# Two-layer graph transformer: expert slots gathered and results scattered by token, and the last stage's norm, sums and weights in smaller groups

## Chip, cores and metric

The kernel runs on one core of one Trainium2 chip. The metric is the device time of one execution in microseconds (us), here the median of three runs. A core has TensorE (PE, matrix products), VectorE (DVE), ScalarE (ACT), GpSimd (POOL) and SyncE (SP), each with its own instruction stream; they meet only at semaphores. SP, ACT and POOL also issue DMA transfers.

## The reference

1250 tokens of 512 features go through two layers; each adds, to the residual x, a graph part, an attention part and a feed-forward part, with a layer norm ahead. What the change touches:

```python
xn = _layernorm(x)
x = x + gnn0(xn) + linear_attention0(xn)
x = x + ffn0(_layernorm(x))        # 8 experts, top 2:
#   scores = softmax(xf @ gate_w + gate_b); top_w, top_i = top_k(scores, 2), top_w normalised
#   for e: out += combine[:, e] * (gelu(xf @ w1[e] + b1[e]) @ w2[e] + b2[e])
xn = _layernorm(x)
x = x + gcn1(xn, t_emb) + flow_attention1(xn)
x = x + ffn1(_layernorm(x))        # one expert of 16 for all tokens:
#   scores = softmax(mean_over_tokens(xn) @ Wg + bg); idx = argmax; y = gate * (xn @ We[idx] + be[idx])
```

## The kernel before, in words

The tokens lie in 10 tiles of 125 partitions (`x_res`). The program is a row of blocks; in a block every engine has its own list of instructions, and no engine begins the next block before all have ended this one.

**Stages.** First the adjacency counts and the first norm (25 windows in which VectorE writes one-hot tiles and TensorE multiplies them), then layer 0's graph and attention parts, ending in normed rows `rows1` and the gate's logits; then the gate block; then the expert block; then layer 1's block of results (the "results block"), its hops, its attention, and the last block of all.

**Slots.** Each token goes to two experts. An expert's tokens are packed into slots of 128 rows, with at least one slot each; the number of slots is known only at run time (here 24). Before, slots live in device memory: `slots_x` holds the inputs, `slots_y` the results. SP fills `slots_x` with zeros in the first stage (L351, L355). In the gate block VectorE finds, for each token and choice, the row `place_i` (L931); POOL then writes the normed rows there with 20 indirect DMAs (10 tiles by 2 choices, L946), reads the table of slot counts into registers (`read_table`, L820, 16 loads; every engine does so), and waits for all writes before the block can end.

**Expert loop.** For each expert and slot g, TensorE makes the hidden columns (`hid_p`, L1036), turns the next slot's rows into columns (`turn`, L1018) and makes the second product (L1045) from high and low parts; ACT takes the Gelu (L1066) and, per expert, the high part of w2 (`w2_high`, L1054); VectorE splits the hidden values (L1085, L1087), copies the turned slot (L1090) and adds the bias into `y_sb` (L1093); POOL takes the low part of w2 (`w2_low`, L980) and issues the weight loads of the expert after the next (L828 to L831), two buffers for weights. SP loads slot g+1 into `slot_r` (L1005) and stores `y_sb` to `slots_y` (L1007).

**Results block.** POOL gathers each token's two results from `slots_y` by `place_i` (20 indirect DMAs into 4 buffers, L1138); VectorE adds them with the weights `choice` (L1152), takes statistics, and norms five tiles at a time; TensorE turns them and multiplies (L1177). Between the two halves VectorE also makes the time embedding and bias rows (L1161 to L1164).

**Last stage.** While the attention's last batches run, VectorE adds tile i of the output product (`out_tile`, L1583) and takes statistics; the norm is applied in two halves (tiles 0 to 4, 5 to 9), turned by TensorE through one bank of PSUM (`norm_turn`, bank 7) and copied to columns by ACT (L199). A block of its own then loads the gate's weights (L1647). In the last block VectorE sums all 1250 columns (L1694), the expert is picked (L1713), SP loads its weights and bias (L1655, L1656), ACT and VectorE split them (L1688, L1720), and TensorE multiplies tile by tile (L1676).

## Time and profile before

| | us |
|---|---|
| runs (3), median | 1263.16 |
| runs, lowest and highest | 1262.92 and 1272.64 |
| the profiled execution, its own time | 1256.42 |
| its span on the core | 1254.5 |
| busy: PE, PEld (weight loads) | 1053.5, 755.6 |
| busy: DVE, ACT, POOL | 578.5, 269.2, 171.6 |

The span is what the profiler records of one execution; the 1.9 us around it are launch and end. The profiled execution is 6.74 us under the median of the runs. PE is busy 84% of the span as a mean over stages; where it idles for long is what matters here. In the rows further down a timeline row gives the start, the length, the engine, the line, the operation with its output and inputs, how many instructions were merged, and in brackets how long the engine was idle before and what released it.

### The profile page before, as it was taken

The page shows a single profiled execution, that of the slowest core. Times are in us where ns is not written, and L with a number is a line of the kernel's source. Part 1 is how long each engine was busy: PE and PEld are TensorE (multiplying, and loading weights), DVE is VectorE, ACT ScalarE, POOL GpSimd, SP SyncE. Part 2 cuts the span into 40 slices and gives each one's busy share as a digit, 9 for nine tenths or more (in the row PEclk, how much of TensorE's full clock was granted, in tenths as well). Part 3 has the DMA queues.
Part 4 walks back from the last instruction along what each step waited for, and adds up shares of the span by engine and source line. Part 5 has one row for each costly group of instructions (what it writes and reads, how often), then busy time and mean ns, then how long its engine had stood idle before and what let it go on. Part 6 is the DMA issues. An engine that isn't in the chain of part 4 may idle for free. (4 is left out here: it accounts for less than half of the span.)

```text
span 1254.5 us, 15894 instructions
## 1 busy us (share of the span) xinstructions
PE 1053.5 (84%) x5373; PEld 755.6 (60%) x5373; DVE 578.5 (46%) x1472; ACT 269.2 (21%) x582; POOL 171.6 (14%) x155
## 2 busy tenths in 40 slices
PE   1799999999999505999999999717899989899828
PEld 0355558744444205989988989613577866666526
DVE  4887760135443502554535545365441034845554
ACT  0232230111000103432332333102201122312230
POOL 0000103000000073340412415142000000000000
PEclk9799999999999757999999999958999997989959
DMA  8500012000000355163145145254001000000012
GB/s 273 214 1 1 1 61 93 2 1 0 1 0 1 142 140 185 52 235 124 55 162 185 49 169 187 69 152 150 1 2 34 1 1 1 1 1 2 1 43 82
DMA packets 41311, 90.11 MB, mean 72 GB/s; under 512 B 10379, under 2 KB 11460, under 8 KB 41246
## 3 DMA queue, kind: packets, MB, share of 16 engines
q1 hardware_dynamic: 23970, 49.64, 11.3%
q0 software_dynamic: 15968, 37.05, 9.1%
q10 hardware_dynamic: 1308, 2.56, 0.8%
q8 instruction: 40, 0.66, 0.2%
q14 instruction: 25, 0.20, 0.1%
HBM read 65.79 MB, written 23.41 MB: 71 GB/s over the span
## 5 line engine op out<-in xcount | busy, mean ns | idle before, releaser
L1036 PEld LDWEIGHTS bank<-slot_c,w_sb 128*128 128x128 f32 x1536 | 177.3, 194 | 3.0 <-DVE slot_c L1075 1.2
L1036 PE MATMUL bank<-slot_c,w_sb 128*128 128x128 f32 x1536 | 177.6, 277 | 0.8 <-DVE slot_c L1075 0.8
L1066 ACT ACTIVATE hid<-bank,b_sb 128x128 f32<-128x128 f32 x192 | 70.5, 367 | 203.1 <-PE bank L1036 202.9
L980 POOL TENSOR_TENSOR w_lo<-w_sb,w_hi 128x512 fp32r<-128x512 f32 x64 | 79.9, 1280 | 217.5 <-ACT w_hi L1054 217.5
L1085 DVE CAST hid_hi<-hid 128x128 fp32r<-128x128 f32 x192 | 62.3, 325 | 54.6 <-ACT hid L1066 54.6
L1045 PE MATMUL bank<-w_hi,hid_hi 128*128 128x512 f32 x192 | 77.2, 402 | 0.0
L1045 PE MATMUL bank<-w_lo,hid_hi 128*128 128x512 f32 x192 | 75.1, 391 | 0.0
L1045 PE MATMUL bank<-w_hi,hid_lo 128*128 128x512 f32 x192 | 74.8, 389 | 0.0
L242 PE MATMUL bank<-w_kv,xn_c 128*125 128x512 f32 x160 | 73.0, 599 | 0.0
L1323 PE MATMUL bank<-xn_c,qi 128*128 128x250 f32 x320 | 69.4, 380 | 2.8 <-PEq L1228 2.8
L1323 PEld LDWEIGHTS bank<-xn_c,qi 128*128 128x128 f32 x320 | 61.6, 193 | 10.7 <-issue 3.2
L1087 DVE TENSOR_TENSOR hid_lo<-hid,hid_hi 128x128 fp32r<-128x128 f32 x192 | 63.9, 333 | 6.6
L1093 DVE TENSOR_TENSOR y_sb<-bank,b_sb 128x512 f32<-128x512 f32 x24 | 16.6, 691 | 105.5 <-PE bank L1045 105.5
L503 PE MATMUL bank<-hot_pair,hot_src 125*125 125x500 bf16 x175 | 50.9, 409 | 13.0 <-DVE hot_pair L441 13.0
L1018 PE MATMUL bank<-ident,slot_r 128*128 128x128 f32 x100 | 15.9, 283 | 52.9 <-DMA slot_r<-slots_x 52.9
L441 DVE TENSOR_SCALAR hot_pair<-iota,pair 125x500 bf16<-125x500 f16 x175 | 59.5, 340 | 0.0
L946 POOL DMA_INDIRECT slots_x<-rows,place_i x20 | 24.0, 1198 | 232.9 <-DVE place_i L931 227.1
L440 DVE TENSOR_SCALAR hot_src<-iota,src_lo 125x125 bf16<-125x125 f16 x175 | 46.1, 264 | 17.5 <-issue 9.5
L503 PEld LDWEIGHTS bank<-hot_pair,hot_src 125*125 125x125 bf16 x175 | 24.1, 140 | 38.5 <-DVE hot_pair L441 21.1
L242 PEld LDWEIGHTS bank<-w_kv,xn_c 128*125 128x125 f32 x160 | 28.4, 188 | 29.8 <-issue 29.0
L1054 ACT CAST w_hi<-w_sb 128x512 fp32r<-128x512 f32 x64 | 34.0, 617 | 49.6 <-PEq L850 49.6
L1018 PEld LDWEIGHTS bank<-ident,slot_r 128*128 128x128 f32 x100 | 11.7, 145 | 54.4 <-DMA slot_r<-slots_x 54.4
(302 smaller groups left out, 1791.3 us busy)
## 6 DMA issues: line engine op xcount, KB each, us to landing
w_sb<-in_L_ffn_w POOLq DMA_DIRECT2D x12, 2048.0 KB, 11.1
w_sb<-in_L_ffn_w SPq DMA_DIRECT2D x4, 2048.0 KB, 10.4
slots_x<-zeros SPq DMA_DIRECT2D x14, 512.0 KB, 5.6
slot_r<-slots_x SPq DMA_DIRECT2D x25, 256.0 KB, 2.8
slots_y<-y_sb SPq DMA_DIRECT2D x24, 256.0 KB, 2.0
out_x<-x_res SPq DMA_DIRECT2D x10, 250.0 KB
x_res<-in_x ACTq DMA_DIRECT2D x2, 1120.0 KB
w_kv<-in_L_mix_w_qkv SPq DMA_DIRECT2D x1, 2048.0 KB, 8.3
```

Source lines behind the costliest of these rows:

```text
L242: ins = nc.tensor.matmul(out, xn_c[:, b, i * TP:(i + 1) * TP], w_kv[:, b, g * D:(g + 1) * D], start=b == 0, stop=b == KB - 1)
L440: V.tensor_scalar(hot_src[:, k], iota[0:TP, 0:TP], src_lo[:, bass.ds(first + k, 1)], None, ALU.is_equal)
L441: V.tensor_scalar(hot_pair[:, k], iota[0:TP, :], 512.0 * w, pair[:, bass.ds(first + k, 1)], ALU.add, ALU.is_equal).then_inc(s_hot, 1)
L503: nc.tensor.matmul(bank[0:TP, w % 2, 0:WC], hot_src[:, k], hot_pair[:, k], start=k == 0, stop=False, skip_group_check=True).then_inc(s_use ...
L980: nc.gpsimd.tensor_tensor(w2_lo[:, e % 2, f], w2_sb[:, e % 2, f], w2_hi[:, e % 2, f].bitcast(F32), ALU.subtract).then_inc(s_wlo, 1)
L1036: ins = nc.tensor.matmul(hid_p[:, f % 4], w1_sb[:, q, b, f * P:(f + 1) * P], slot_c[:, b], start=b == 0, stop=b == KB - 1)
L1045: ins = nc.tensor.matmul(y_p, left[:, f], right[:, q, f], start=f == 0 and k == 0, stop=f == FB - 1 and k == 2)
L1054: nc.scalar.copy(w2_hi[:, e % 2, f], w2_sb[:, e % 2, f]).then_inc(s_whi, 1)
L1066: nc.scalar.activation(hid[:, f], hid_p[:, f % 4], ACT.Gelu, bias=b1_sb[:, q, f:f + 1]).then_inc(s_gelu, 1)
L1085: nc.vector.tensor_copy(hid_hi[:, f], hid[:, f]).then_inc(s_hhi, 1)
L1087: nc.vector.tensor_tensor(hid_lo[:, f], hid[:, f], hid_hi[:, f].bitcast(F32), ALU.subtract).then_inc(s_hlo, 1)
L1323: ins = nc.tensor.matmul(banks3(h % 2)[:, c, 0:CW], wqk1[:, b, h * P:(h + 1) * P], xn_c[:, b, c * CW:(c + 1) * CW], start=b == 0, stop=b = ...
```

## The change

**Slots by gather, results by scatter.** `slots_x` and `slots_y` go, and with them the zero fill and its buffer. SP stores `rows1` in token order to `rows_d` (four DMAs at the end of layer 0's attention block, each half when its rows are normed). In the gate block VectorE and TensorE invert the places: one-hot tiles of slot number and of row in the slot, 20 small products summed in one bank, and from these for every slot row the token (`gather_i`) and the row of the result (`scatter_i`). POOL then gathers a slot's 128 rows straight into `slot_r`, slot by slot, and scatters `y_sb` to `rows_y` (first choices in rows 0 to 1249, second choices behind them), waiting for each scatter to land (`s_sc`). SP issues the weight loads, VectorE takes `w2_low`. At the loop's end SP and ACT load the results of the two choices back in five groups of tiles each, inside the expert block. The results block has no POOL work; the time embedding and bias rows move behind the second half.

```diff
+                    for c in range(2):
+                        sp.wait_ge(s_normed, NT + (c + 1) * HALF)
+                        ...
+                            sp.dma_start(rows_d.rearrange("(t p) d -> p t d", p=TP)[rows, tiles], rows1[rows, tiles]).then_inc(s_rows, 16)
...
+                        pe.wait_ge(s_part, 1)
+                        for n in range(2 * NT):
+                            pe.wait_ge(s_spot, n // NT + 1)
+                            ins = nc.tensor.matmul(bank[:, 3, 0:2 * SUBS], hot_spot[:, n], hot_id[:, n].rearrange("p m s -> p (m s)"),
+                                                   start=n == 0, stop=n == 2 * NT - 1)
...
+                        chain(V.tensor_tensor(hot_part[:], ..., ALU.is_equal))
+                        V.tensor_scalar(hot_id[:, :, 1], hot_part[:], smallc[0:TP, 2:3], None, ALU.mult)
+                        V.tensor_tensor(hot_id[:, :, 0], ...).then_inc(s_part, 1)
+                        for c in range(2):
+                            V.tensor_tensor(hot_spot[:, c * NT:(c + 1) * NT], ..., ALU.is_equal).then_inc(s_spot, 1)
+                        dve.wait_ge(s_inv_t, 1)
+                        ...
+                        V.scalar_tensor_tensor(gather_i[:], token[:], 0.0, wrap[:], ALU.max, ALU.add).then_inc(s_ids, 1)
...
-                        pool.wait_ge(s_pl, 1)
-                        for i in range(NT):
-                            for c in range(2):
-                                pool.indirect_dma_start(out=slots_x, ...).then_inc(s_sc, 16)
+                        pool.wait_ge(s_ids, 1)
+                        nc.gpsimd.tensor_copy(gather_now[:], gather_i[:, 0:1]).then_inc(s_now, 1)
+                        pool.wait_ge(s_now, 1)
+                        pool.wait_ge(s_rows, 64)
+                        gather(pool)
                         tables["pool"] = read_table(pool)
-                        pool.wait_ge(s_sc, 16 * 2 * NT)
...
+                            with pool.Fori(0, count) as i:
+                                ...
+                                pool.wait_ge(s_xt, g + 2)
+                                nc.gpsimd.tensor_copy(gather_now[:], gather_i[:, bass.ds(g + 2, 1)]).then_inc(s_now, 1)
+                                ...
+                                gather(pool)
+                                ...
+                                pool.wait_ge(s_ye, g + 2)
+                                pool.indirect_dma_start(out=rows_y, ..., in_=y_sb[:], in_offset=None).then_inc(s_ys, 16)
+                                pool.wait_ge(s_ys, g * 16 + 16)
+                                pool.sem_inc(s_sc, 1)
...
-                                dve.wait_ge(s_yst, 16 * g + 16)
+                                dve.wait_ge(s_sc, g + 1)
                                 nc.vector.tensor_tensor(y_sb[:], y_p, b2_sb[:, q], ALU.add).then_inc(s_ye, 1)
+                            if e + 1 < E0:
+                                w2_low(e + 1)
```

**The last stage.** The norm of the last stage goes in groups of 5, 3 and 2 tiles; the turns from tile 6 on use two banks; the column sums go in three parts, two of them ahead of the last block; the gate's weights are loaded in the results block, and the block that loaded them is gone; the picked weights come in four pieces on two queues, and the bias no longer holds up the split.

```diff
+LAST_NORMS = ((0, 5), (5, 8), (8, 10))
+SUMMED = ((0, 2), (2, 8), (8, 10))
...
-            behind = 1 if which == 3 else 2
+            behind = 1 if which == 3 and i <= 6 else 2
...
-                        return {6: (0, 1), 7: (2,), 8: (3,), 9: (4,)}.get(i, ())
+                        return {6: (0, 1), 7: (2, 3), 8: (4, 5), 9: (6, 7)}.get(i, ())
...
-                        return {7: (0, 1), 8: (2,), 9: (3,)}.get(i, ())
+                        return {7: (0, 1), 8: (2, 3), 9: (4, 5)}.get(i, ())
...
-                        for tok in token_halves:
-                            nc.scalar.copy(xh_c[:, :, tok], xn_c[:, :, tok]).then_inc(s_xh, 1)
+                        nc.scalar.copy(xh_c[:, :, token_halves[0]], ...)
                         act.wait_ge(s_e1, 1)
                         nc.scalar.activation(eg[:], lg[:], ACT.Exp, ...)
-                        act.wait_ge(s_we, 32)
+                        load_picked(act, 1)
+                        nc.scalar.copy(xh_c[:, :, token_halves[1]], ...)
```

Where the instructions now stand, at three places. GpSimd in the gate block and at the expert block's head, before (`rows_66` are the normed rows) and then now:

```order
L940 UNCONDITIONAL_BRANCH
L946 DMA slots_x<-rows_66,place_i 3584x512 x20
L820 TENSOR_LOAD table_i
L820 ISA x2
L821 TENSOR_LOAD table_i
```

```order
L985 UNCONDITIONAL_BRANCH
L989 COPY gather_now<-gather_i 128x1
L825 DMA slot_r<-rows_d,gather_now 128x512
L831 TENSOR_LOAD table_i
L831 ISA x2
L832 TENSOR_LOAD table_i
```

One gather of 128 rows stands ahead of the 16 table loads where 20 writes stood.

VectorE at the border of two experts, now: the last operations of one expert's loop, the new low parts (`w_lo`, eight of them), and the first of the next expert's loop:

```order
L1149 COPY slot_c<-bank 128x512
L1151 REGISTER_ALU
L1152 TENSOR_TENSOR y_sb<-bank,b_sb 128x512
L1140 REGISTER_ALU
L1140 COMPARE_AND_BRANCH
L1128 TENSOR_TENSOR w_lo<-w_sb,w_hi 128x512 x8
L1140 UNCONDITIONAL_BRANCH
L1140 ISA
L1144 CAST hid_hi<-hid 128x128
L1146 TENSOR_TENSOR hid_lo<-hid,hid_hi 128x128
```

Before, these eight stood on GpSimd; now the next expert's first hidden values wait behind them on VectorE.

VectorE behind tile 9 of the output product, now (`adj` is the room that the normed rows use, `mean_part` the sums):

```order
L167 TENSOR_SCALAR rs_var<-moments 125x2
L188 TENSOR_SCALAR adj<-x_res,moments,rstd 125x512 x2
L148 RECIPROCAL rstd<-rs_root 125x2
L149 TENSOR_TENSOR rs_tmp<-rstd 125x2
L150 TENSOR_TENSOR rs_tmp<-rs_tmp,rs_var 125x2
L151 TENSOR_SCALAR rs_tmp<-rs_tmp 125x2
L152 TENSOR_TENSOR rstd<-rstd,rs_tmp 125x2
L188 TENSOR_SCALAR adj<-x_res,moments,rstd 125x512 x2
L1640 TENSOR_REDUCE mean_part<-xn_c 128x4 x2
```

Four rows are normed behind tile 9 where six were, and two of the three sums stand there ahead of the block's end.

## Rows read from the trace of the kernel before

**Rows 1.** Windows: ends, length, each engine's busy time, PE clock, DMA share, GB/s

```profile
450.00:475.00 25.00, 0.00 (x0) 0.00 (x0) 0.00 (x0) 0.00 (x0) 16.68 (x15) 0.50 0.69 173
```

**Rows 2.** Timeline, TensorE's first turn: start, length, what, [idle before, releaser]

```profile
482.31 1.12 PE L1018 MATMUL bank<-ident,slot_r 128*128 128x128 f32 x4 [47.95 <-DMA slot_r<-slots_x]
```

**Rows 3.** Timeline, GpSimd, first and last of 20 indirect writes

```profile
441.19 1.38 POOL L946 DMA_INDIRECT slots_x<-rows,place_i  x1 [227.14 <-DVE place_i L931]
...
469.76 1.19 POOL L946 DMA_INDIRECT slots_x<-rows,place_i  x1 [0.30 <-issue]
```

**Rows 4.** Timeline, SyncE's queue, load of slot 0

```profile
478.71 0.34 SPq L997 DMA_DIRECT2D slot_r<-slots_x  x1
```

**Rows 5.** Chain of waits: start, length, piece; a register load on SyncE

```profile
1209.00 0.45 SPq L1654
```

**Rows 6.** Timeline, VectorE, last operation of the gate stage

```profile
440.69 0.17 DVE L931 CAST place_i<-slot_row 125x20 uint32<-125x20 f32 x1
```

**Rows 7.** View of the tile got: landing of the 20 indirect gathers

```profile
DMA to landing us min/median/max: 5.4/5.8/11.3
```

**Rows 8.** Waits, 494 to 812: who <- whom, total us, times, longest

```profile
PE bank L1018 <- DMA slot_r<-slots_x: 4.9, 6, 1.7
```

**Rows 9.** Timelines, TensorE and VectorE in the expert loop

```profile
500.18 7.30 PE L1036 MATMUL bank<-slot_c,w_sb 128*128 128x128 f32 x64
...
527.81 1.32 DVE L1085 CAST hid_hi<-hid 128x128 fp32r<-128x128 f32 x1 [0.50 <-ACT hid L1066]
...
540.88 0.23 DVE L1085 CAST hid_hi<-hid 128x128 fp32r<-128x128 f32 x1 [0.50 <-ACT hid L1066]
```

**Rows 10.** Timelines, VectorE and TensorE, loop's end to layer 1's first turns

```profile
806.89 0.69 DVE L1093 TENSOR_TENSOR y_sb<-bank,b_sb 128x512 f32<-128x512 f32 x1 [4.47 <-PE bank L1045]
810.31 0.17 DVE L1145 TENSOR_SCALAR rs_var<-deg 125x10 f32<-125x10 f32 x1 [2.73 <-PEq L974]
...
821.62 0.75 DVE L1152 SCALAR_TENSOR_TENSOR x_res<-got,choice,x_res 125x512 f32<-125x512 f32 x1 [8.79 <-DMA got<-slots_y,place_i]
...
844.56 1.53 DVE L1152 SCALAR_TENSOR_TENSOR x_res<-got,choice,x_res 125x512 f32<-125x512 f32 x2
...
861.85 0.17 DVE L159 TENSOR_SCALAR rs_var<-moments 125x5 f32<-125x5 f32 x1
...
841.15 4.75 PE L193 MATMUL bank<-ident,xn_rows 125*128 125x125 f32 x20 [34.40 <-DVE xn_rows L180]
...
863.92 1.09 PE L193 MATMUL bank<-ident,xn_rows 125*128 125x125 f32 x4 [7.02 <-DVE xn_rows L180]
```

**Rows 11.** Timelines, VectorE and ScalarE, last norm to last product

```profile
1183.93 0.69 DVE L1583 TENSOR_TENSOR x_res<-x_res,bank 125x512 f32<-125x512 f32 x1 [4.33 <-PE bank L1549]
...
1187.15 2.37 DVE L180 TENSOR_SCALAR adj<-x_res,moments,rstd 125x512 f32<-125x512 f32 x5
1197.91 5.36 DVE L1694 TENSOR_REDUCE mean_c<-xn_c 128x4 f32<-128x5000 f32 x1 [8.39 <-PEq L1644]
...
1208.83 0.14 DVE L1713 CAST pick_i<-sc 1x1 int32<-1x1 f32 x1
1208.90 5.41 DVE L1716 TENSOR_TENSOR xl_c<-xn_c,xh_c 128x2500 fp32r<-128x2500 f32 x2
1217.91 2.50 DVE L1720 TENSOR_TENSOR we_lo<-w_e,we_hi 128x512 fp32r<-128x512 f32 x4 [3.60 <-ACT we_hi L1688]
...
1195.74 0.58 ACT L199 COPY xn_c<-bank 128x500 f32<-128x500 f32 x1 [1.25 <-PE bank L193]
1197.89 4.46 ACT L1683 CAST xh_c<-xn_c 128x2500 fp32r<-128x2500 f32 x2 [1.57 <-PEq L1644]
...
1217.19 2.18 ACT L1688 CAST we_hi<-w_e 128x512 fp32r<-128x512 f32 x4 [9.86 <-DMA b_e<-in_L_ffn_be]
```

**Rows 12.** Timelines, SyncE's queue and VectorE during the zero fill

```profile
23.71 15.60 SPq L351 DMA_DIRECT2D slots_x<-zeros  x14
...
46.06 0.26 DVE L440 TENSOR_SCALAR hot_src<-iota,src_lo 125x125 bf16<-125x125 f16 x1 [1.61 <-issue]
```

More of the change, by code:

```diff
@@ L171, in norm_rstd @@
         def norm_rstd(dve, chain, which, c):
[L172 removed]
+            tiles = norm_tiles(which, c)
             dve.wait_ge(s_sqrt, 2 * which + c + 1)
@@ L183, in turn_bank @@
         def turn_bank(which, i):
-            return (7, 2)[i % 2] if which == 0 else 7 if which == 3 else (6 if which == 1 else 0) + i % 2
+            return (7, 2)[i % 2] if which == 0 else (7, 5)[i >= 6 and i % 2] if which == 3 else (6 if which == 1 else 0) + i % 2
         def norm_turn(pe, which, i, rows):
@@ new lines, in _ @@
+                        pool.sem_inc(s_sc, 1)
+                        pool.wait_ge(s_xt, 1)
+                        pool.wait_ge(s_ids, 2)
+                        nc.gpsimd.tensor_copy(gather_now[:], gather_i[:, 1:2]).then_inc(s_now, 1)
+                        pool.wait_ge(s_now, 2)
+                        gather(pool)
+                        for e in range(E0):
+                            count, base = table[e]
+                            with pool.Fori(0, count) as i:
+                                g = nc.s_assert_within(base + i, 0, SLOTS - 2, skip_runtime_bounds_check_because=(
+                                    "the experts' slots number SLOTS - 1 at most, as their sizes sum to 2 N"))
+                                pool.wait_ge(s_xt, g + 2)
+                                nc.gpsimd.tensor_copy(gather_now[:], gather_i[:, bass.ds(g + 2, 1)]).then_inc(s_now, 1)
+                                pool.wait_ge(s_now, g * 2 + 3)
+                                pool.sem_inc(s_passed, 1)
+                                gather(pool)
+                                nc.gpsimd.tensor_copy(scatter_now[:], scatter_i[:, bass.ds(g, 1)]).then_inc(s_now, 1)
+                                pool.wait_ge(s_now, g * 2 + 4)
+                                pool.wait_ge(s_ye, g + 2)
+                                pool.sem_inc(s_passed, 1)
+                                pool.indirect_dma_start(
+                                    out=rows_y, out_offset=bass.IndirectOffsetOnAxis(ap=scatter_now[:, 0:1], axis=0),
+                                    in_=y_sb[:], in_offset=None).then_inc(s_ys, 16)
+                                pool.wait_ge(s_ys, g * 16 + 16)
+                                pool.sem_inc(s_sc, 1)
@@ L1603, in _ @@
                             out_tile(i)
-                        norm_rstd(dve, chain, 3, 1)
-                        for i in range(HALF, NT):
+                        norm_rstd(dve, chain, 3, 2)
+                        for i in range(8, NT):
                             norm_row(dve, 3, i, norm_rows)
+                        column_sums(1)
+                        column_sums(2)
                     @block.scalar
```

291 lines of the change are left out of this document (161 added, 130 removed).

## The prediction

> **What bounds the kernel now.** I read the windows first, then the timelines where TensorE (PE) idles, then the waits of the expert loop. From 450 to 475 us only POOL works, and the PE clock stands at 0.50, the 1.2 GHz level [rows 1]. PE's first turn of the expert stage comes after 47.95 us of idling [rows 2]: VectorE is done at 440.86 [rows 6], then POOL issues 20 indirect writes until 470.95 [rows 3], and the next block begins near 478.7 [rows 4]. The 7.7 us between are mostly the 16 table loads, if each is 0.45 [rows 5]: 7.2. At the other end of the loop PE idles 34.40 us and then 7.02 [rows 10] while results are gathered. The third gap is the last stage, from tile 9's add at 1183.93 to the split of the picked weights at 1217.19 [rows 11]. Between the first two gaps the loop is bound by PE: a slot takes 13.07 us (540.88 less 527.81 [rows 9]), and PE waits for slots only 4.9 us in all [rows 8]. So there are three gaps to win in, and a loop that can be spoiled.
>
> **The gate block.** Twenty issues go, one gather comes, and the inversion comes ahead of it. VectorE adds four operations over 20 columns (0.17 and a gap each [rows 6]: 0.8), three over 580 and two over 1280 columns (0.69 for 512 [rows 10]: 2.3 and 3.4) and four small ones behind the products (0.8). No row shows the 20 small bf16 products: they cost nothing or, at a turn's 1.12 for four [rows 2], 5.6, half of it beside VectorE's second large tile; I take 1.5, nearer to nothing as they stream 58 columns. Sum 8.8: the ids are there at 449.7. With a copy and an issue (0.2 and 1.38 [rows 3]) POOL is free at 451.3 instead of 470.95. The table loads follow in both, so the block ends 19.7 us earlier, near 459.0 (15 to 22 with both ends of the products and of the large tiles). VectorE still computes the weights (1.3) before its own loads, so it ends no later. Slot 0 lands 5.8 after issue [rows 7], 455.7, before the block starts; so the turn need not wait the 3.6 us from load to turn (482.31 less 478.71 [rows 2, 4]), less 0.2: 3.4. Together 23.1. Next in line are the first expert's low parts, now on VectorE: 8 x 0.63 [rows 11] = 5.0 beside the 7.30 of hidden products [rows 9].
>
> **The loop.** SP's load of slot g+1 stood in its queue behind the store of slot g-1, so it went out about 7.3 us before its turn; with a weight load in the way that was too short six times. Now POOL issues the gather right after the previous turn: 12.4 us ahead (13.07 less a turn). It needs 5.8, and 0.6 for wake-up and ids. The 4.9 us go. The scatter is issued after `y_sb` and waited for: POOL's round is 6.5 (turn, product, add: 13.07 less 7.30, plus 0.69) and 6.2, so it is back before the next turn, barely. SP's stores and loads leave its queue to the weights. The 64 low parts move to VectorE: 5.0 per expert, behind the last add. VectorE is then 5.7 behind the product's end (0.69 and 5.0), and the first hidden pair is ready at about 6.3; PE asks for it at 7.9 (7.30 and a turn), and from there needs one per 0.65 while VectorE takes about 0.55. So it is covered, by 1.6 us; without the cover it costs up to 64 x 0.63 = 40. POOL's own w_lo made VectorE's cast 1.32 instead of 0.23 [rows 9]; that goes too. Gain 4.9.
>
> At this place the Trainium skill warns ("SBUF — State Buffer", section "SBUF: two separate sides"): a VectorE copy or cast in a two-port mode locks GpSimd out while it writes descriptors, so indirect DMAs look blocked. No row before shows the two together in the loop; by that rule at most the eight casts of a slot, 8 x 0.23 = 1.9, are added to a landing, which leaves it under the bound below and only raises the chance of the late gathers.
>
> **The results.** The add ends at 807.58 [rows 10]; scatter 5.8 and wake-ups 0.4: 813.8. SP and ACT issue ten loads each, at 0.34 [rows 4] and some gap 4.0: 817.8; hand-over 0.4: 818.2. Then the root of the degrees, 821.62 less 8.79 less 810.31 = 2.5 [rows 10]: VectorE is ready at 820.7, no earlier than its first add before (821.62). But nothing holds it up from there: 5.1 MB are asked for from 813.8 on, and the fill issued 7.3 MB in 15.6 us [rows 12], so all is there by about 828. A tile takes two adds (1.53) and statistics (0.69 and 0.2): 2.4. Five: 832.7; root and rows (2.07 from variance to first turn [rows 10], of it 1.6 before the rows, rows 2.37 [rows 11]): 836.7; five more: 848.7 instead of 861.85. PE's first turn comes at 834.8, and its five turns and three products lasted 15.75 before (841.15 to 863.92 less 7.02), so it is done at 850.5 as the sixth turn falls due at 850.8. Gain 13.1. The time and bias rows, now behind the second half, cost ACT some 2 us; PE has a turn, a product and free banks to cover it, else 2 us.
>
> The skill's fit for a GpSimd DMA ("DMA: Bandwidth & Descriptors", section "Anatomy of one DMA — SWDGE (gpsimd) path") is 2.0 us plus size over 436 GB/s, 2.6 here; with it this sum would be 3 us better. The trace has 5.4 to 11.3 for the gather [rows 7], which stands.
>
> **The last stage** [rows 11]. Two tiles instead of one are turned in bank 7 ahead of tile 9's product; such a step is 1.83 (0.58 and 1.25), and 1.4 of it delays: tile 9's add at 1185.3. Tiles 4 and 5 take two steps, 1188.8; tiles 6 to 9 have two banks, 0.9 each: 1192.4. The sum over tiles 2 to 7 is 3000 of 5000 columns, 3.2 from 1190.5, the last 1.1: 1194.8; hand-over, now without the block of loads, 0.5: 1195.3. The large sum was from 1197.91 to 1203.3, with one operation more behind; now 0.3. So the means start 7.9 us earlier, the pick (one operation less) 8.1, at 1200.9. ACT reads the register and issues (1.7), casts the second half (4.46/2 = 2.2): 1204.8; VectorE's second half (5.41/2 = 2.7): 1207.5; the first low part (0.63) 1208.1 instead of 1218.5. The weights then have 5 us from issue, against 8.2 from pick to cast with the bias before. Gain 10.4 (7 to 12: if the pieces take the old 8.2, 7). The tiles behind it keep PE's pace.
>
> **The zero fill.** It moved nothing that anyone waits for, but VectorE stood 1.61 without a releaser in it [rows 12]; three windows of counts lie in that stretch and PE waits for VectorE there. Between 0 and 5; I take 2.
>
> **Sum.** 23.1 + 4.9 + 13.1 + 10.4 + 2.0 = 53.5. The profiled execution of 1256.42 (span 1254.5) would come to 1202.9; the median of the runs lies 6.74 above it, so 1263.16 - 53.5 = 1209.7.
>
> **Rivals.** (a) Late gathers at the borders: in six of them a weight load of 4 MB goes with scatter and gather. If both land at 11.3 [rows 7], the gather is there 0.2 + 11.3 + 0.6 + 11.3 = 23.4 after the add's start; its turn is due two hidden products, a turn and a product later, 20.4: 3.0 x 6 = 18, so 1228. For it: the maximum was taken under a weight load. Against: it was the first of four in a queue. (b) VectorE is not covered at the borders: 40 less, 1250. Against: 1.6 us of cover; for: the cover hangs on 0.55 a pair. (c) Slower: POOL's single chain becomes the loop's bound. From one turn to the one after the next runs turn, product, add, scatter, gather: 7.5 + 2L, against 26.1 for two slots; it decides from L = 9.3, and the kernel loses from 9.3 + 48.6/24 = 11.3 on, the worst landing seen. With L = 11.8 it adds 60 and takes back 4.9: 1275. For: 48 indirect DMAs now lie on the loop's own path; against: the median 5.8, and nothing else loads for most slots.
>
> **How the numbers follow.** Forecast 0.70; beyond it on the good side (fill 5, cheap products, below 1197) 0.05 of that. (a), whole or in part, 0.17; (b) 0.06; (c) 0.04; small remainder to the same side as (b), 0.03. The range 1197 to 1228 takes in the ends of the gate block (15 to 22), of the fill and the split, and (a). A measurement of this kernel tells about 1% from no change, 12.6 us: forecast and (a) are faster, (b) lies on the edge; faster 0.93, same 0.03, slower 0.04.
>
> **What would show it.** PE's first turn of the expert stage near 459 rather than 482; 24 slot periods of 13.1 with no wait at the turn; POOL's indirect DMAs landing in about 6 us in the loop; tile adds in the results block 2.4 apart without a DMA wait; the means about 1.5 us rather than 7 behind the last copy. I am wrong if turns wait for slots, if hidden products at a border wait for VectorE, or if the gate block ends later than 463.

## The result, and the profile after

The changed kernel takes 1209.78 us (median of 4 runs, 1209.18 to 1216.85), the kernel before beside it 1263.72 (1262.92 to 1272.64); the ratio is 0.957, with an interval of 0.9515 to 0.9626: faster, by 47 to 61 us. The forecast was 1209.7. That the two agree to a tenth is partly luck, as the sections below show: of the five terms one was twice what came (13.1 against 6.2), one half of it (2.0 against 4.2), and the profiled executions moved by 46.1 us only, not by 53.5.

The profiled execution of the changed kernel took 1210.23 us; its span is 1208.4 at a mean clock of 0.936, before 1254.5 at 0.919. I read the spans by landmarks, each found in a timeline of both:

| landmark | before | after | earlier by | of it new |
|---|---|---|---|---|
| PE's first turn of the expert stage | 482.31 | 455.04 | 27.3 | 27.3 |
| VectorE's last result add of the loop | 806.89 | 773.87 | 33.0 | 5.7 |
| last w_g product of the results block | 891.6 | 852.4 | 39.2 | 6.2 |
| first select product of layer 1's attention | 1035.40 | 996.39 | 39.0 | -0.2 |
| second swap product, at the end of that stretch | 1054.05 | 1022.89 | 31.2 | -7.8 |
| tile 8's add in the last stage | 1177.54 | 1142.70 | 34.8 | 3.6 |
| first low part of the picked weights | 1217.91 | 1172.08 | 45.8 | 11.0 |
| end of the span | 1254.5 | 1208.4 | 46.1 | 0.3 |

The last column is what the stretch from the landmark above adds.

**The gate block.** Timelines of VectorE, GpSimd and TensorE; they answer to [rows 1 to 4, 6]:

```profile
435.97 0.17 DVE L950 TENSOR_SCALAR part_no<-slot_row 125x20 f32<-125x20 f32 x1
...
443.03 0.19 DVE L968 SCALAR_TENSOR_TENSOR gather_i<-token,wrap 128x29 uint32<-128x29 f32 x1
...
444.31 0.17 DVE L976 TENSOR_TENSOR choice<-r,sm 125x10 f32<-125x10 f32 x1
...
444.08 1.14 POOL L825 DMA_INDIRECT slot_r<-rows_d,gather_now  x1 [0.58 <-POOL gather_now L989]
...
440.36 0.64 PE L888 MATMUL bank<-hot_id,hot_spot 125*128 125x58 bf16 x10 [10.71 <-DVE hot_spot L961]
441.67 0.67 PE L888 MATMUL bank<-hot_id,hot_spot 125*128 125x58 bf16 x10 [0.67 <-DVE hot_spot L961]
455.04 1.09 PE L1069 MATMUL bank<-ident,slot_r 128*128 128x128 f32 x4 [12.70 <-PEq L867]
```

The 20 issues of [rows 3] are one. The inversion runs from 435.97 to 443.22, and the small products are ten in 0.64 us and ten in 0.67. But the turn still comes 9.8 us behind POOL's issue and 10.6 behind VectorE's last operation, with no busy engine between: there the table is read. Register loads are left out of a timeline, but the view of their line in the program has them (shortest, median, longest ns; first and last start). VectorE's are the last to end; PE's last one starts at 451.5, POOL's at 452.7:

```profile
L832 DVEq TENSOR_LOAD <-table_i x8: 298/302/312, 445.1 to 454.1; - x8
```

**The loop.** The view of the tiles `slot_r` and `rows_y`, landings of the gathers and then of the scatters:

```profile
DMA to landing us min/median/max: 3.2/3.5/6.6
...
DMA to landing us min/median/max: 2.7/2.8/8.1
```

The waits from 455 to 776 (who <- whom, total, times, longest):

```profile
POOL rows_y L1044 <- DVE y_sb L1152: 98.5, 23, 4.9
POOL gather_now L1036 <- PE bank L1069: 96.3, 18, 10.2
...
POOL gather_now L1036 <- DMA rows_y<-y_sb,scatter_now: 42.7, 6, 7.4
```

The six waits of PE's turn for a slot [rows 8] are gone; PE waits for nothing there but 0.8 us for the first slot's columns. VectorE's last two result adds start at 760.80 and 773.87: 13.07 apart, as [rows 9] had it. A gather lands in 3.5 us and a scatter in 2.8, not in the 5.8 of [rows 7]. The last row is six of the borders between two experts: there POOL waits up to 7.4 us for a scatter, while 4 MB of weights are under way.

**The results block.** VectorE, TensorE and SyncE's queue; the counterpart of [rows 10]:

```profile
773.87 0.69 DVE L1152 TENSOR_TENSOR y_sb<-bank,b_sb 128x512 f32<-128x512 f32 x1 [4.46 <-PE bank L1096]
...
787.16 1.54 DVE L1207 SCALAR_TENSOR_TENSOR x_res<-got,choice,x_res 125x512 f32<-125x512 f32 x2
...
789.56 1.51 DVE L1207 SCALAR_TENSOR_TENSOR x_res<-got,choice,x_res 125x512 f32<-125x512 f32 x2
...
801.23 3.44 PE L201 MATMUL bank<-ident,xn_rows 125*128 125x125 f32 x16 [27.48 <-DVE xn_rows L188]
804.91 0.62 PE L201 MATMUL bank<-ident,xn_rows 125*128 125x125 f32 x4 [0.24 <-ACT xn_c L207]
814.59 12.18 PE L1231 MATMUL bank<-w_g,xn_c 128*125 128x512 f32 x24 [9.06 <-DMA bias<-in_L_mix_b_out]
...
784.54 0.41 SPq L1272 DMA_DIRECT2D w_g<-in_L_gnn_W  x1
...
800.35 4.05 SPq L1276 DMA_DIRECT2D bias<-in_L_mix_b_out  x1
```

The adds are 2.40 apart (787.16, 789.56) with no wait for a DMA, as forecast. But PE, done with its five turns at 805.5, stands 9.06 us until 814.59, and the releaser is the load of a bias row that was issued at 800.35 and took the queue 4.05 us to accept. Windows of the stretch (PE, PEld, DVE, ACT, POOL busy; clock; DMA share; GB/s):

```profile
785.00:790.00 5.00, 0.00 (x0) 0.00 (x0) 3.63 (x10) 1.05 (x2) 0.00 (x0) 0.50 1.07 244
...
805.00:810.00 5.00, 0.53 (x4) 0.30 (x4) 4.76 (x10) 0.86 (x2) 0.00 (x0) 0.76 0.49 180
...
815.00:820.00 5.00, 5.00 (x9) 2.02 (x9) 4.52 (x15) 0.21 (x1) 0.00 (x0) 0.71 1.01 406
```

All 16 DMA engines are full (a share of 1.07) at some 245 GB/s while the results come in; the loads of w_g, the time weights and the three bias rows were issued behind them. From 805 on the engines are half busy (0.49), so the last rows are not late for want of room alone; why the last one landed some 10 us behind its acceptance no run shows. The load that runs at 815 moves 406 GB/s.

**The last stage.** VectorE and ScalarE; the counterpart of [rows 11]:

```profile
1150.47 0.69 DVE L1644 TENSOR_TENSOR x_res<-x_res,bank 125x512 f32<-125x512 f32 x1 [3.15 <-PE bank L1605]
...
1155.03 4.37 DVE L1640 TENSOR_REDUCE mean_part<-xn_c 128x4 f32<-128x3000 f32 x2
1159.70 0.17 DVE L1765 TENSOR_REDUCE mean_c<-mean_part 128x4 f32<-128x12 f32 x1 [0.30 <-PEq L1554]
...
1165.03 0.14 DVE L1782 CAST pick_i<-sc 1x1 int32<-1x1 f32 x1
...
1172.08 2.49 DVE L1788 TENSOR_TENSOR we_lo<-w_e,we_hi 128x512 fp32r<-128x512 f32 x4
...
1155.39 1.06 ACT L207 COPY xn_c<-bank 128x500 f32<-128x500 f32 x2 [0.69 <-PE bank L201]
...
1170.98 2.18 ACT L1759 CAST we_hi<-w_e 128x512 fp32r<-128x512 f32 x4 [1.62 <-DMA w_e<-in_L_ffn_We]
```

From tile 9's add to the first low part it is 21.6 us, before 34.0 (1217.91 less 1183.93). Tile 9's add itself stands 7.77 behind tile 8's (1150.47 less 1142.70), before 6.39: the two further turns delay it by 1.4. Net 11.0.

**The clock.** In the stretch of layer 1's attention in which PE multiplies by the select matrix, after (windows, columns as above):

```profile
1000.00:1010.00 10.00, 10.00 (x28) 7.63 (x28) 4.56 (x8) 0.93 (x2) 0.00 (x0) 0.50 0.01 2
```

PE is busy throughout and is granted 0.50, the 1.2 GHz level, as in the next 10 us; the change edits none of these products. It costs 7.8 us against the kernel before, and in the second such stretch the kernel before was at the lower level for a while and this one is not: 3.6 back.

### The profile page after: what moved, and what is told of

Read it like the earlier page. It is cut to its first block and busy times, and to the rows that moved or that the text cites. A ratio compares the mean times of both kernels' runs of the same rounds, so it can differ in the third digit from the quotient of the medians.

```text
span 1208.4 us, 16056 instructions
## 1 busy us (share of the span) xinstructions
PE 1053.0 (87%) x5393; PEld 758.0 (63%) x5393; DVE 599.3 (50%) x1557; ACT 269.4 (22%) x583; POOL 87.1 (7%) x126
## 5 line engine op out<-in xcount | busy, mean ns | idle before, releaser
L1144 DVE CAST hid_hi<-hid 128x128 fp32r<-128x128 f32 x192 | 46.0, 240 | 45.0 <-ACT hid L1117 43.1
L1379 PEld LDWEIGHTS bank<-xn_c,qi 128*128 128x128 f32 x320 | 61.6, 193 | 10.6 <-issue 3.2
L1146 DVE TENSOR_TENSOR hid_lo<-hid,hid_hi 128x128 fp32r<-128x128 f32 x192 | 57.0, 297 | 6.6
L1389 PE MATMUL bank<-xn_c,adj 128*128 128x250 f32 x160 | 44.8, 434 | 1.6 <-ACT adj L1454 1.6
L497 PEld LDWEIGHTS bank<-hot_pair,hot_src 125*125 125x125 bf16 x175 | 24.2, 141 | 35.1 <-DVE hot_pair L435 18.8
L1231 PE MATMUL bank<-w_g,xn_c 128*125 128x512 f32 x80 | 37.0, 615 | 9.1 <-DMA bias<-in_L_mix_b_out 9.1
L1299 PE MATMUL bank<-xw_hi,adj 125*125 125x512 f32 x100 | 40.3, 403 | 1.1 <-DVE x_res L1318 1.1
L632 PE MATMUL bank<-adj,xn_lo 125*128 125x500 f32 (+1 forms) x120 | 41.1, 357 | 0.0
L1096 PEld LDWEIGHTS bank<-w_lo,hid_hi 128*128 128x128 f32 x192 | 36.0, 188 | 8.1
```

The lines of the kernel that those rows point to most:

```text
L497: nc.tensor.matmul(bank[0:TP, w % 2, 0:WC], hot_src[:, k], hot_pair[:, k], start=k == 0, stop=False, skip_group_check=True).then_inc(s_use ...
L632: ins = nc.tensor.matmul(bank[:, n % 2, 0:w], cast(part[0:TP, s, feats]), adjacency[:, s, a:a + w], start=s == 0 and k == 0, stop=s == NT ...
L1096: ins = nc.tensor.matmul(y_p, left[:, f], right[:, q, f], start=f == 0 and k == 0, stop=f == FB - 1 and k == 2)
L1144: nc.vector.tensor_copy(hid_hi[:, f], hid[:, f]).then_inc(s_hhi, 1)
L1146: nc.vector.tensor_tensor(hid_lo[:, f], hid[:, f], hid_hi[:, f].bitcast(F32), ALU.subtract).then_inc(s_hlo, 1)
L1379: ins = nc.tensor.matmul(banks3(h % 2)[:, c, 0:CW], wqk1[:, b, h * P:(h + 1) * P], xn_c[:, b, c * CW:(c + 1) * CW], start=b == 0, stop=b = ...
```

## The experiments

A, B, C and D are the theories that stand in the quoted text ahead of each result. They are judged by the timelines first. Medians of different series are set side by side in places; the kernel before itself had medians from 1260.2 to 1264.1 us in them, so a difference of some 4 us between two such medians says nothing by itself.

**e1, e2: each change alone.** e1 is the kernel before with the last stage's edits, e2 the changed kernel with the last stage as before. The halves are those of the two diffs above; for e2, for instance:

```diff
-LAST_NORMS = ((0, 5), (5, 8), (8, 10))
-SUMMED = ((0, 2), (2, 8), (8, 10))
...
-            wg = sb("wg", [P, KB, E1], scope=layer1)
+                wg = sb("wg", [P, KB, E1], scope=scope)
```

> The kernel before with the last stage's change alone. Theory A (the terms add, and the last stage is worth what the traces show behind tile 9's add: 34.6 us from that add to the first low part of the picked weights before, 21.6 after, so 13.0): median 1263.7 - 13 = 1251, and the 21.6 is seen again. The forecast's term of 10.4 gives 1253. Theory B (part of the 13 is lent by the other change, through the clock or through the order of loads): less than 9 us, 1255 or more, and more than 25 us from the add to the low part.

> The changed kernel with its last stage as before, so the slots' change alone. Theory A (terms add): 1209.8 + 13 = 1223; PE's first turn of the expert stage near 455, the loop end near 775, PE's first product of the results block 9 us behind its turns, as in the changed kernel. Theory B (they share a gain): below 1219. On the stretch of layer 1 in which the profile of the changed kernel shows the clock at 0.50 for some 25 us, theory C (it comes with every run of this form) sees it again; theory D (chance of one execution) sees 1.00 there and a span some 8 us shorter.

e1: 1248.25 us (1246.76 to 1250.42), 12.1 under the 1260.35 of the kernel before beside it, ratio 0.9895 (0.9841 to 0.9949). e2: 1230.06 (1222.31 to 1232.28), ratio 0.9755 (0.9701 to 0.9808). VectorE's timeline in e1, tile 9's add and the low parts:

```profile
1188.70 0.69 DVE L1599 TENSOR_TENSOR x_res<-x_res,bank 125x512 f32<-125x512 f32 x1 [3.14 <-PE bank L1560]
...
1210.10 2.49 DVE L1743 TENSOR_TENSOR we_lo<-w_e,we_hi 128x512 fp32r<-128x512 f32 x4
```

The same in e2:

```profile
1148.92 0.69 DVE L1628 TENSOR_TENSOR x_res<-x_res,bank 125x512 f32<-125x512 f32 x1 [4.33 <-PE bank L1594]
...
1182.91 2.50 DVE L1765 TENSOR_TENSOR we_lo<-w_e,we_hi 128x512 fp32r<-128x512 f32 x4 [3.16 <-ACT we_hi L1733]
```

From tile 9's add: 21.4 with the new last stage, 34.0 with the old one. The last stage's gain is its own (A). The two medians' gains, 12.1 and 30.3, sum to 42.4, where 1260.35 less the 1209.78 of the changed kernel is 50.6; with intervals of 7 us each that neither shows nor excludes a shared part. The profiled executions show none: e2's first low part stands 10.8 us behind that of the changed kernel (1182.91 less 1172.08), near the 11.0 of the table. The clock's stretch is at 0.50 throughout in both (26.5 us from the first select product to the swap product, against 18.65 in the kernel before), as theory C said, and for e1 it cannot come from the slots.

**e3: the zero fill put back.**

> The changed kernel with the 18 loads of zeros of the kernel before put back into the first stage (to two arrays that nothing reads). Theory A (the transfers hold up the engines' instructions in the first stage): VectorE's idle time without a releaser ahead of the one-hot tiles grows from 5.1 to about 8.7 us up to 110 us, the gate block and PE's first turn come 4.0 to 4.5 later (459.3), median 1214. The forecast's term: 2 us, 1211.8. Theory B (the fill cost nothing, and the 4.5 came from something else that left with the change): the first turn stays within 0.5 of 455.0.

```diff
+                    for c in range(SLOTS // 2):
+                        sp.dma_start(fill[:, c * width:(c + 1) * width], zeros[:]).then_inc(s_zfill, 16)
+                    ...
+                    sp.wait_ge(s_zfill, 16 * ((2 * SLOTS - SLOTS_SURE) // 2))
```

VectorE's groups up to 110 us, after, the one-hot tiles (behind the bar: busy, mean ns, idle before and on whom):

```profile
L434 DVE TENSOR_SCALAR hot_src<-iota,src_lo 125x125 bf16<-125x125 f16 x98 | 25.6, 261 | 5.9 <-issue 5.1 <-PE bank L497 0.8
```

The same group in e3:

```profile
L449 DVE TENSOR_SCALAR hot_src<-iota,src_lo 125x125 bf16<-125x125 f16 x98 | 25.4, 259 | 9.5 <-issue 8.6 <-PE bank L512 0.8
```

And PE's first turn in e3:

```profile
459.27 1.09 PE L1084 MATMUL bank<-ident,slot_r 128*128 128x128 f32 x4 [12.69 <-PEq L882]
```

The idle time without a releaser goes from 5.1 to 8.6, and the first turn from 455.04 to 459.27: 4.2, as A said. What holds VectorE up there no run shows. The median moves only from 1209.78 to 1210.96, the profiled span by 1.4. In the results block PE still waits for the same bias row, and its first product there is 3.2 later, not 4.2; the rest went before the select products, where the clock of one execution differs by as much. So the fill is worth 4.2 at the turn, and what of it reaches the end is less than the runs tell apart.

**e4: a wait on w_g alone.**

> The changed kernel in which PE waits for w_g alone (a semaphore of its own) ahead of the first product of the results block, not for all six loads of that block. Theory A (w_g is there in time, the bias rows behind the results are what is late): the first product follows the fourth turn at once, near 805.6 instead of 814.6, the hops begin 8 to 9 us earlier, median 1201.5. Theory B (w_g itself lands behind the 5 MB of results): the first product not before 811, median 1206 or more. Theory C (ACT's copies, which wait for the bias sum at 820.5, stop PE after its fourth product): the first product early, but the hops gain less than 4 us.

```diff
-                        pe.wait_ge(s_wg, 96)
+                        pe.wait_ge(s_wgx, 16)
...
-                        sp.dma_start(w_g[:], blocks(t["L1_gnn_W"])).then_inc(s_wg, 16)
+                        sp.dma_start(w_g[:], blocks(t["L1_gnn_W"])).then_inc(s_wgx, 16)
```

The view of the tile `w_g` (shortest, median and longest ns; first and last start):

```profile
L1231 PE MATMUL bank<-w_g,xn_c x80: 591/592/665, 805.0 to 842.5; 128*125 128x512 f32 x80
```

The w_g products run from 805.0 to 842.5 instead of 814.6 to 852.4, and the median is 1200.47 (1199.31 to 1210.28), ratio 0.9538 (0.9473 to 0.9604), 9.3 under the changed kernel (60 under the kernel before beside it, where the changed kernel was 54 under its own): A, by the products. w_g was there; PE waited for bias rows that only VectorE needs, and that later. ACT's copies, which wait for the bias sum, did not stop it (not C).

**e5: POOL reads its table first.**

> The changed kernel with POOL's 16 table loads ahead of its first gather (the table is ready at 434.4, the gather's ids at 443.2), so that they lie in a wait and no longer behind the gather. Theory A (the forecast's: POOL's loads behind its last issue end the gate block, 445.2 to 455.0): the next block begins at about 452 or earlier, where VectorE's loads end (444.5 and 16 by 0.45), median 3 us or more under 1209.8. Theory B (VectorE, which reads the table last of all behind the weights, ends the block at 455.0): PE's first turn stays at 455.0 within 0.3, median unchanged.

```diff
+                        tables["pool"] = read_table(pool)
                         pool.wait_ge(s_ids, 1)
                         ...
                         gather(pool)
-                        tables["pool"] = read_table(pool)
```

The first turn of the profiled execution stands 10.7 behind VectorE's last operation (446.17 to 456.9), after 10.7 (444.31 to 455.04); the median is 1208.09, ratio 0.9579 (0.9563 to 0.9595). B: with POOL out of the way VectorE's loads, begun behind the weights, still end the block (its last one starts at 456.0, PE's at 453.4).

**e6: each scatter three times.**

> The changed kernel with each slot's results scattered three times, one after the other, each waited for. Theory A (with the landings that the trace shows, 2.8 for the scatter and 3.5 for the gather, POOL's chain is 7.5 + 3.5 + 3 x 2.9 = 19.7 of the 26.1 that two slots have, and VectorE's next add comes 13.07 after the last, 9.5 after which the third scatter has landed): slot period stays 13.07, median within 3 us of 1209.8. Theory B (the forecast's landing of 5.8, by which the chain would be 7.5 + 4 x 5.8 = 30.7): 2.3 us per slot, 55 in all, median 1265. Theory C (quiet slots stand it, the six borders, where a scatter took 8.1, don't): 3 to 15 us per border, 1228 to 1300.

```diff
-                                pool.indirect_dma_start(out=rows_y, ...).then_inc(s_ys, 16)
-                                pool.wait_ge(s_ys, g * 16 + 16)
+                                for k in range(3):
+                                    pool.indirect_dma_start(out=rows_y, ...).then_inc(s_ys, 16)
+                                    pool.wait_ge(s_ys, g * 48 + 16 * (k + 1))
```

1273.45 (1272.57 to 1274.11), ratio 1.0104 (1.0087 to 1.0121). Timelines of POOL around one border, and of PE's turn there:

```profile
504.16 1.22 POOL L1045 DMA_INDIRECT rows_y<-y_sb,scatter_now  x1 [0.82 <-POOL scatter_now L1040]
512.65 0.97 POOL L1045 DMA_INDIRECT rows_y<-y_sb,scatter_now  x1 [7.27 <-DMA rows_y<-y_sb,scatter_now]
519.38 0.97 POOL L1045 DMA_INDIRECT rows_y<-y_sb,scatter_now  x1 [5.75 <-DMA rows_y<-y_sb,scatter_now]
522.69 0.18 POOL L1036 COPY gather_now<-gather_i 128x1 uint32 x1 [2.34 <-DMA rows_y<-y_sb,scatter_now]
...
527.01 1.11 PE L1071 MATMUL bank<-ident,slot_r 128*128 128x128 f32 x4 [4.89 <-DMA slot_r<-rows_d,gather_now]
```

VectorE's adds are 13.07 to 14.1 apart in slots without a weight load and 20.8 to 22.0 at six borders (501.41 and 522.24 here). The median alone would fit B as well; the spacing of the adds does not. For the quiet slots A holds, nearly: three scatters at 3.5 from issue to issue just reach POOL's bound. At a border the first two take 8.5 and 6.7, and some 8 us are lost: C. The chain through POOL is a real bound at borders; with one scatter of at most 8.1 it is not reached.

**e7: the low parts of w2 on POOL again.**

> The changed kernel with the low parts of w2 taken by POOL again, behind the last scatter of each expert. Theory A (the forecast's: POOL's large operations make VectorE's casts beside them slow, 1.32 instead of 0.23, and delay the gather behind them by about 4.7 - 5.1 of idle, so by nothing): from the first turn to the last add 319.5 to 322, median 1209 to 1213, mean of the casts back from 240 to about 320 ns. Theory B (the low parts on POOL hold up gathers at the seven borders): turns wait, 3 us or more per border, median 1230 or more. Theory C (VectorE's low parts are themselves what the first slot of an expert waits for): faster, below 1206.

```diff
-                            if e + 1 < E0:
-                                w2_low(e + 1)
+                            if e + 1 < E0:
+                                w2_low(e + 1)
```

1260.61 us (1256.19 to 1268.88, 10 runs), ratio 1.0006 (0.9977 to 1.0036): the whole gain of the change is gone. The removed lines are VectorE's, the added ones POOL's, behind an expert's last scatter. Timelines of POOL at one border, and of PE between two groups of its second product:

```profile
504.34 1.01 POOL L1050 DMA_INDIRECT rows_y<-y_sb,scatter_now  x1 [4.77 <-DVE y_sb L1153]
512.64 9.92 POOL L1026 TENSOR_TENSOR w_lo<-w_sb,w_hi 128x512 fp32r<-128x512 f32 x8 [7.29 <-DMA rows_y<-y_sb,scatter_now]
...
518.98 0.49 PE L1104 MATMUL bank<-w_hi,hid_hi 128*128 128x512 f32 x1 [0.35 <-POOL w_lo L1026]
```

The low parts queue behind POOL's wait for the border's scatter (7.29 idle), begin at 512.64 and take 1.24 each, against 0.61 on VectorE (4.90 for eight), and the second product needs one for each of its groups. VectorE's adds there are 502.84 and 523.78, 20.9 apart instead of 13.07, and the loop lasts 349.9 from first to last add instead of 300.7. Of the theories B (1230 or more) has the size, but not the way: it had turns wait, and none did. It is PE's second product that waits, by a queue on POOL that none of the theories had named. The move of the low parts is what the slots' change stands on, not a detail of it.

**e8, e10: PE kept busy ahead of the select products.** Both have e4's wait; the added products write a bank that nobody reads. e8 has 16 of them ahead of the select products (below), e10 has 9 there and 5 ahead of the second swap product.

> As the run in which PE waits for w_g alone (1200.5), and in layer 1's attention PE makes 16 products on a bank that nobody reads, in the 4.3 us in which it waits for VectorE's last low part ahead of the select products; they add work that the reference does not ask for. Theory A (the idle time lets the clock fall, and it stays at the lower level for the whole stretch): the select products run at clock 1.00, 10 to 7 us less, median 1191 to 1193. Theory B (the clock falls for another reason, as the select products or their sparse rows are what does not keep it up): 0.50 as before within some us, median 1199 to 1202. Theory C (the added products take the place of the wait and delay the select products): 1201 to 1204.

> As the run in which PE waits for w_g alone (1200.5), with 9 added products instead of 16 ahead of the select products (16 took 6.9 us where 4.3 were idle, so 0.43 each), and 5 more in the 2.4 us of idle ahead of the second swap product. Theory A (the clock stays up where PE has no idle time): 1.00 in both places, the select products begin no later than without the added ones (986.3), median about 1190. Theory B (the second idle time does not matter or 9 are too few): 0.50 in the stretch behind one of the two, 1195 or more.

```diff
+                        for n in range(16):
+                            nc.tensor.matmul(bank[:, 3, 0:CW], w_v1[:, n % KB, 0:P], xn_c[:, n % KB, 0:CW], start=True, stop=True)
                         pe.wait_ge(s_lo, NC)
```

PE's timeline in e8, the added products (two instructions each):

```profile
982.18 6.91 PE L1420 MATMUL bank<-xn_c,adj 128*128 128x250 f32 x32
```

A window of e8 in the stretch:

```profile
990.00:995.00 5.00, 5.00 (x30) 4.01 (x27) 3.58 (x5) 0.93 (x2) 0.00 (x0) 1.00 0.00 0
```

Two windows of e10, at the point where the clock falls:

```profile
986.00:989.00 3.00, 3.00 (x17) 2.60 (x17) 2.28 (x3) 0.00 (x0) 0.00 (x0) 0.89 0.02 5
989.00:992.00 3.00, 3.00 (x11) 2.19 (x11) 0.56 (x2) 0.93 (x2) 0.00 (x0) 0.50 0.00 0
```

e8: 1195.32 (1192.94 to 1199.27), ratio 0.9497 (0.9474 to 0.9519); PE has no idle time, the clock stays at 1.00, and the stretch lasts 15.8 us instead of 26.5, though the 16 products took 6.9 where 4.3 were idle. e10: 1195.31 (1191.44 to 1198.33), ratio 0.9444 (0.9375 to 0.9513); with 0.53 us of idle left the clock falls some 3 us into the stretch all the same and stays low to its end. The medians of e4 and e8 differ by 5.2 in intervals that overlap, their profiled spans by 7.1 (1198.2 and 1191.1). A is right that the stretch can run at 1.00, and wrong that it takes the 4.3 us of idle time to bring the fall; that the added products are what held the clock rests on one profiled execution.

**e9: the table read where nobody waits.**

> As the run in which PE waits for w_g alone (1200.5), and the table of slot counts is read where nobody waits for it: POOL ahead of its first gather, PE's first five pairs ahead of the twenty small products and three pairs behind them, VectorE one pair in the gate block and each later pair at its expert's start. Theory A (two engines' loads, each some 0.6 us, end the gate block: VectorE's 16 from 444.5 and POOL's 16 from 445.2 to 455.0): with all of them moved the block ends near 446, slot 0 lands at about 448 (issue 444.1 and 3.5), PE's first turn comes 6 to 8 us earlier, median 1193. Theory B (something else ends the block 9.8 us behind the gather, as the reading of POOL's table alone moved nothing): first turn not earlier than 454, median 1200. Theory C (VectorE's later pairs, 1.2 us at each of seven borders, spoil the cover of the low parts): first turn early, but 1 us or more given back per border.

```diff
+                        pe.wait_ge(s_table, 1)
+                        tables["pe"] = [read_pair(pe, e) for e in range(5)]
                         pe.wait_ge(s_part, 1)
...
-                        tables["dve"] = read_table(dve)
+                        tables["dve"] = read_pair(dve, 0)
...
-                            count, base = table[e]
+                            count, base = read_pair(dve, e) if e else tables["dve"]
```

Timelines of POOL and PE:

```profile
448.03 1.14 POOL L825 DMA_INDIRECT slot_r<-rows_d,gather_now  x1 [0.63 <-POOL gather_now L996]
...
451.92 1.09 PE L1075 MATMUL bank<-ident,slot_r 128*128 128x128 f32 x4 [6.25 <-PEq L870]
```

The turn comes 3.9 behind the gather's issue instead of 11.0: A. What ends the block now is POOL's DRAIN, the instruction with which an engine's list for a block ends; it stands 3.8 us, until 3.6 us behind the gather's issue; PE and VectorE are done at 449.0:

```profile
L870 POOLq DRAIN  x1: 3824/3824/3824, 447.8 to 447.8; - x1
```

As a gather lands in 3.5 us (the median), the block now waits for the gather itself and little more. In this execution the whole gate block stands 3.3 us later than in the changed kernel (the first step of the inversion at 439.30 instead of 435.97), so the turn is 7.1 us earlier counted from the gather's issue, and 3.1 counted from the span's start. From first turn to last add it is 318.7 us (451.9 to 770.6), as after (318.8), so nothing is given back at the borders. 1192.91 (1189.06 to 1196.75), ratio 0.9419 (0.9352 to 0.9487).

**e11: e9 and e10 together.**

> Both of these together: the kernel that the runs point to. If the gains add: 1200.5 - 7 - 10 = 1183; if one of them fails, 1190 to 1194.

1192.82 (1190.22 to 1198.28), ratio 0.9435 (0.9365 to 0.9506). It beats both kernels, but is not told apart from e9: the gains did not add in the median. In its profiled execution the select stretch lasted 17.4 us, with the same code 26.2 in e10.

**e12: the kernel before once more.**

> The kernel before, unchanged, to see a second execution of it. Theory A (its first profiled execution, 6.7 us under the median of its runs, was one in which the clock came back early in layer 1's select products, 7 us behind their start, and the usual one is like that of all kernels since): 0.50 for the whole stretch, some 16 us from the first select product to the swap product become about 26, span 1257 to 1262. Theory B (the kernel before always recovers early, and its other runs lose their time elsewhere): 1.00 from some 7 us behind the stretch's start.

Two windows of the select stretch:

```profile
1040.00:1045.00 5.00, 5.00 (x18) 4.13 (x17) 2.84 (x4) 0.00 (x0) 0.00 (x0) 0.50 0.00 0
1045.00:1050.00 5.00, 5.00 (x25) 3.71 (x24) 2.78 (x4) 1.25 (x3) 0.00 (x0) 0.94 0.00 0
```

B: the stretch lasts 18.8 us, the clock is back some 7 us into it, and this execution took 1256.53 us, where its runs beside e9 to e11 have a median of 1264.1. What those lose is in no trace here.

## Why the prediction came out, point by point

- **The gate block** (23.1): 27.3 less e3's 4.2 are 23.1. Its pieces missed and cancelled. The inversion took 7.25 and not 8.8: its five large tiles took 4.8 and not 5.7, and VectorE stood 0.76 for the products and not 1.5. The reading of the table is the piece with the wrong mechanism. In the kernel before, the 7.7 us behind POOL's last issue were not "mostly the 16 table loads": POOL read the table beside its own issues and its last load ended at 472.9, 2.0 behind the last issue (470.95). Then it stood until 476.5, where the wait for the 20 writes passed, and 1.7 us in its DRAIN:

```profile
L821 POOLq TENSOR_LOAD <-table_i x8: 609/899/1266, 454.4 to 472.2; - x8
...
L850 POOLq DRAIN  x1: 1699/1699/1699, 476.7 to 476.7; - x1
```

  In the changed kernel these writes are gone, and what ends the block is VectorE, which I wrote "ends no later": 16 loads from 444.5 to 454.4, at 0.62 each and not the 0.45 of [rows 5]. That the old wait for the writes (7.7) and the new reading (9.8) are near each other is luck, and the sum of this term rests on it. e5 shows that POOL's loads were not the bound, e9 that without the loads only the gather's landing is left.
- **The loop** (4.9): 5.7. The waits are gone, as the step said. POOL is not back "barely": it idles 5.1 us before the turn. The landing was mis-sized, 5.8 against 2.8 and 3.5. In [rows 7] up to four gathers, one for each buffer, could be under way at once. The fit of the Trainium skill ("DMA: Bandwidth & Descriptors", section "Anatomy of one DMA — SWDGE (gpsimd) path") gives 2.6 as an estimate, which I set aside; the trace's 2.8 and 3.5 are nearer to it than to [rows 7].
- **The results** (13.1): 6.2, the step that failed. VectorE's side is right to a few tenths: first add 12.6 behind the last add's end (13.1 in the sum), five tiles 12.0, PE's first turn 26.7 (27.2). The failed sentence is "so all is there by about 828": I took the rate at which the fill was issued (7.3 MB in 15.6 us) for that of these loads, which came at some 245 GB/s, and did not count that PE waits for all six loads behind them. They were there 36 us after the first was issued, not 14. e4 takes the wait away: its last w_g product is 49.1 earlier than before, less the 33.0 up to the loop's end 16.1 for this term.
- **The last stage** (10.4): 11.0. The delay of 1.4 is exact. By the sum the last copy should end 7.1 behind tile 9's add and the means begin 10.0 behind it; it was 6.0 and 9.2. The sign "about 1.5 us" for the time from copy to means does not follow from that sum, which has 2.9; it was 3.3. From the pick to the first low part it took 6.9 where the sum has 6.6. (1188.8 should be 1189.0 by its own terms.)
- **The zero fill** (2.0): 4.2 at the turn, mis-sized, inside the bounds given.
- **The sum.** The five terms measured 50.2 of the 53.5. The profiled executions have 46.1, as the clock took 7.8 in one stretch and gave 3.6 in another, which the forecast had no term for. The medians have 53.9, in an interval of 47 to 61. So the 6.74 us that I carried from profiled execution to median did not carry over (in the changed kernel the median lies 0.45 below the profiled execution), and its loss and the missing terms are of one size. The agreement to 0.1 us is no test of the terms; the landmarks and runs are.
- **The rivals.** (a) did not occur: at a border the scatter took at most 8.1 and a gather 6.6, by the forecast's own arithmetic 15.5 us against 20.4; e6 shows the border loss once two more scatters are added. (b) did not occur: no second product waited for a low part; e7, where they do wait, though in POOL's queue and not in VectorE's, loses 49 us. (c) needs landings of 9.3 in quiet slots; they were 3.5. The Trainium skill ("SBUF — State Buffer", section "SBUF: two separate sides") has a VectorE cast or copy in a two-port mode hold up POOL's writing of descriptors. The forecast allowed 1.9 for that (8 x 0.23 is 1.8); gathers did land 0.7 later than scatters, but no run separates a cause of that.

**Left open.** Why the select stretch of the kernel before, and of e6, gets its clock back after some 7 us, and that of eight other profiles not at all; the same code, the same idle time of 4.32 ahead of it. And why the runs of the kernel before spread over 15 us with its two profiled executions near the low end: the record has the mean granted clock of most executions, and it is as a rule lower where the time is longer (0.921 to 0.925 in the four of 1255.8 to 1256.4 us, 0.909 to 0.916 in the five of 1269 to 1271), so a part of the loss goes with the clock, but in which stretches no trace shows.

## What to carry over

When loads are bundled behind a big transfer, list for each waiting engine the last load its wait includes, and give the first thing needed a semaphore of its own; here that brought PE's products forward by 9.6 us, against a term of 13. Before an engine gets a wait for a DMA's landing, move from its queue whatever others wait for: the same low parts cost nothing on VectorE and 49 us behind POOL's scatters. Reading a table into registers is work like any other, though a timeline does not show it: 16 loads of 0.6 us ended a block, and e9 won 7 us by reading them earlier or later. And before an idle stretch is put down to such loads, look at the loads: in the kernel before it was a wait for writes to land.

## What was unexpected of the hardware

- A scatter of 128 rows landed in 2.8 us, and in up to 8.1 while 4 MB of weights were loading; three in a row there took 18.5 (504.16 to 522.69).
- With the fill's transfers put back into the first stage VectorE had 3.5 us more idle time for which the profile names no releaser (e3; one such gap is the 1.61 of [rows 12]).
- POOL's table loads ran beside its own 20 indirect writes, and took 0.6 to 1.8 us each there, against 0.28 to 0.49 in the changed kernel.
- POOL's DRAIN at the end of a block lasted until the gather that POOL had issued was due to have landed: it ended 3.5 to 3.6 us behind the issue in e5, e9 and e11, and the median landing is 3.5.
- With PE busy throughout, the clock stayed at 0.50 for some 25 us in one stretch in nine of the profiles, and with the idle time ahead of it filled it stayed at 1.00 once (e8) and fell another time (e10).
- POOL's subtraction of 128 by 512 took 1.24 us, VectorE's 0.61.
